# First chunk's weight splits among the gate network's steps, chunk 1's x fetched ahead of w2, and two bias copies moved to other steps

## Chip, cores and metric

One core of a Trainium2 chip runs the whole program in one launch. The metric is the time of an execution on the device in microseconds (us); lower is better. Engines are TensorE (PE in the profile; PEld is its weight load), VectorE (DVE), ScalarE (ACT), GpSimd (POOL) and SyncE (SP, which only issues DMAs here).

## What is computed

Four layers follow one another, each added to its input. The reference, cut to what matters:

```python
x = x + gate_layer(x, cond)      # pairwise sums and differences, scaled by one gate: x + x * gate
x = x + moe(x, cond)             # shared SwiGLU + 8 experts, the best 2 of the router weighted
def step(carry, xw_t):           # LSTM over T = 512 steps, 8 rows, width 256
    A = xw_t + prev_h @ Wh       # gates i, f, o, g
    next_c = f * prev_c + i * g
    next_h = o * jnp.tanh(next_c)
x = x + lstm(x)
def step(h, z_t):                # leaky scan over the same 512 steps
    gate = jax.nn.sigmoid(h @ Wh.T + z_t @ Wz.T + b)
    h_new = jnp.tanh(h * leak + gate * z_t)
x = x + scan(cond, x)
```

The gate layer's inverse undoes its forward transform, so it comes down to x times a gate that `cond` alone sets; the kernel computes x1 = x * (2 + gate) once per chunk.

## The kernel before

Time is cut into 32 chunks of 16 steps (8 rows each, so 128 tokens). The program is a table of steps: every engine runs the same loop, from `BEGIN` to `END`, over steps s of the recurrence, and does in each step the LSTM's step s, the scan's step s - 11 and what the table gives of the other layers' work. A chunk c has its own count, v = s - `base(c)` with `base(c)` = 16 c - 23; "step 17 of a chunk" is v = 17. So three or four chunks are in work in any one step, and while v = 17 or 18 of a chunk runs, the next chunk is at v = 1 or 2 and the one after it is at v = -15 or -14, where its x1 is computed and split. Steps below 0 have no LSTM step; they are the start, in which chunk 0's first layers run alone.

All matmuls are in float16, each with three products: a number is split into a high half and a low half (its rest). A split takes a ScalarE instruction for the high half (line 445 for weights, 459 for x1) and a VectorE one for the low half (`split_low`, line 528), or a GpSimd one for x1 (line 397). `SPLITS` (lines 270 to 290) is the list of the weights' splits with the step of each; it is sorted by that step, and both engines go through it in that order. Weights wait for their DMA, the low half for the high half.

Engines run their instructions in the order written and wait on semaphores. In a step, the order on ScalarE (lines 453 to 513) is: weight splits, x1's split, the GLU's and the experts' activations and x2's split; then the step's tanhs of the gates, the scan and the state (481 to 498); then, at the end, the bias copies. These copies write the LSTM's biases (`ig_seed`, `fo_seed`) into the two PSUM tiles in which the gates of a half chunk (8 steps) are summed; they need the old half's sums to have been read, and `SEED_AT` says in which step of a chunk they stand for each half. TensorE writes the gates' input part on top from v = 20 (`gate_tile`).

A step's recurrence goes: TensorE multiplies `h_both` by Wh, VectorE sums the two halves (`gate_sums`, line 733), ScalarE takes the tanh (481), VectorE computes `parts` (750), from four slices of `cell_gates`, and the cell state, ScalarE its tanh, VectorE the new `h_both` (775), on which TensorE's next step waits. TensorE fills the rest of a step with pieces of the other layers.

At the start (before line 453 and its like) the gate network runs: two small layers on TensorE (line 801), each with `pre` on VectorE (553) and `sig` on ScalarE (451); `two_plus_gate` (563) ends it. Only then x1 of chunk 0 can be formed (line 692). GpSimd, in its own order, then does chunk 0's x1 low half (397), the router's exponential (421), a chain of linked instructions that splits the biases and fills the seeds (`split_biases`, 362 to 388) and chunk 1's x1 low half. SP issues all loads in one row (lines 315 to 328).

Of the kernel before, what the change touches and what calls it, by code (L numbers as in the profile page):

```python
# [7 lines left out]
ALU = mybir.AluOpType  # L8
# [5 lines left out]
KD = D // P  # L14
# [8 lines left out]
SCALE = 256.0  # L23
# [18 lines left out]
def base(c):  # L42
    return STEPS * c - FIRST_UP
# [40 lines left out]
X1_AT, X1_SPLIT_AT, LOGITS_AT, POW_AT, ROUTING_AT = -15, -14, -13, -10, -9  # L84
X2_AT, X2_LOW_AT = 19, (19, 20)

SEED_AT = ((17, 18), (22, 23))
Z_AFTER, SCAN_INPUTS_AFTER, Y_AFTER = PART, PART + 2, LAG + PART + 3
BEGIN, END = base(0) + X1_AT, T - PART + Y_AFTER


def live(s):
# [15 lines left out]
def build(nc, x, cond, vec_cols, L0_W1, L0_W2, router_W, router_b, w1, w3, w2, W1e, W2e,  # L108
          Wx, Wh, bias_rows, lstm_bias_cols, L3_W, out):
    with ExitStack() as ctx:  # L110
# [156 lines left out]


        every = slice(None)
        SPLITS = [("router", router_p, every, every, routerW[:, 0:KD], SCALE, (w_router, 16), BEGIN)]  # L270
        for q in range(SHARED):
            cols, tiles = slice(2 * P * q, 2 * P * (q + 1)), slice(2 * q, 2 * (q + 1))
            SPLITS += [(f"w1_{q}", w1_p, every, cols, w1_sb, SCALE, (w_glu, 32), -38 + q),
                       (f"w3_{q}", w3_p, every, cols, w3_sb, SCALE, (w_glu, 32), -38 + q),
                       (f"w2_{q}", w2_p, tiles, every, w2_sb, SCALE, (w_glu_down, 16), (-21, -19)[q])]
        UP_SPLIT_AT = (0, 2, 4, 6, 7, 9, 10, 11)
        DOWN_SPLIT_AT = (5, 6, 8, 9, 10, 12, 13, 15)
        for e in range(E):
            tiles = slice(KD * e, KD * (e + 1))
            SPLITS += [(f"W1e_{e}", W1e_p, tiles, every, W1e_sb, SCALE, (w_up[e // 2], 16), base(0) + UP_SPLIT_AT[e]),  # L280
# [25 lines left out]
        @block.sync  # L306
        def _(sp):
            def load(dst, src, s):
                sp.dma_start(dst, src).then_inc(s, 16)

            def load_x(c):
                wait(sp, x1_ready, c - 1)
                sp.dma_start(x_in[:, c % 2], x[:, :, TOK * c:TOK * (c + 1)]).then_inc(x_here[c % 2], 16)

            load(gateW1[:, :, :], L0_W1.rearrange("(k p) n -> p k n", p=P), w_gate)
            load(gateW2[:, :, :], L0_W2.rearrange("(k p) n -> p k n", p=P), w_gate)
            load_x(0)
            load(w1_sb[:, :, :], w1.rearrange("(k p) n -> p k n", p=P), w_glu)
            load(w3_sb[:, :, :], w3.rearrange("(k p) n -> p k n", p=P), w_glu)
            load(w2_sb[:, :, :], w2.rearrange("(k p) n -> p k n", p=P), w_glu_down)  # L320
            for n in range(4):
                tiles, experts = slice(2 * KD * n, 2 * KD * (n + 1)), slice(2 * n, 2 * (n + 1))
                load(W1e_sb[:, tiles, :], W1e[experts].rearrange("e (k p) n -> p (e k) n", p=P), w_up[n])
                load(W2e_sb[:, tiles, :], W2e[experts].rearrange("e (k p) n -> p (e k) n", p=P), w_down[n])
            load_x(1)
            load(Wx_sb[:, :, :], Wx.rearrange("(k p) n -> p k n", p=P), w_x)
            load(Wh_sb[:, :, :], Wh.rearrange("(k p) n -> p k n", p=P), w_h)
            load(leakW[:, :, :], L3_W.rearrange("(k p) n -> p k n", p=P), w_leak)

            for s in range(BEGIN, END + 1):  # L330
                for c, v in live(s):
                    if v == X1_AT + 1 and c + 2 < CHUNKS:
                        load_x(c + 2)
                p = part_at(s, Y_AFTER)
                if p is not None:
                    sp.wait_ge(y_ready, p + 1)
                    sp.dma_start(out[:, :, PTOK * p:PTOK * (p + 1)], y[:, p % 2].rearrange("p k t b -> p k (t b)"))\
                        .then_inc(y_stored[p % 2], 16)
            for r in range(2):
                sp.wait_ge(y_stored[r], 16 * PARTS // 2)  # L340

        @block.gpsimd
        def _(pool):
# [46 lines left out]
            for s in range(BEGIN, END + 1):  # L390
# [1 line left out]
                    split_biases()  # L392
                scan = s - LAG
                for c, v in live(s):
                    if v == X1_SPLIT_AT:
                        pool.wait_ge(x1_high, c + 1)
                        pool.tensor_tensor(x1_p[1][:, c % 2], x1T[:, c % 3], x1_p[0][:, c % 2], ALU.subtract)\
                            .then_inc(x1_low, 1)
# [32 lines left out]
        def _(act):  # L431
# [17 lines left out]
            for n in range(2):  # L449
                act.wait_ge(gate_pre, KD * (n + 1))  # L450
                act.activation(sig[:, n], pre[:, n], ACT.Tanh, scale=0.5).then_inc(gate_tanh_ready, 1)

            for s in range(BEGIN, END + 1):
                split_high(s)
# [61 lines left out]
        def _(dve):  # L516
# [33 lines left out]
            for n in range(2):  # L550
# [5 lines left out]
                if n == 0:  # L556
# [2 lines left out]
                                             op0=ALU.add, op1=ALU.mult).then_inc(gate_hid, 1)  # L559
                    dve.wait_ge(cond_ps_ready, 1)  # L560
                    dve.tensor_copy(cond_logits[:, :], up_ps[1][:, 0, 0:E])
                else:
                    dve.tensor_scalar(two_plus_gate[:, :, :], sig[:, 1], 0.5, 2.5, ALU.mult, ALU.add)\
                       .then_inc(two_ready, 1)
# [95 lines left out]
            def early(s):  # L660
# [14 lines left out]
                for c, v in live(s):  # L675
# [12 lines left out]
                    if v == X1_AT:  # L688
                        dve.wait_ge(x_here[c % 2], 16 * (c // 2 + 1))
                        if c == 0:  # L690
# [2 lines left out]
                                          x_in[:, c % 2].rearrange("p k (t b) -> p k t b", b=B),  # L693
                                          two_plus_gate[:, :, :].unsqueeze(2).broadcast_to([P, KD, STEPS, B]),
                                          ALU.mult).then_inc(x1_ready, 1)
                    for q in HID_EARLY_AT:
                        if v == HID_EARLY_AT[q]:
                            glu_hid(c, q, hid).then_inc(glu_done, 1)
# [323 lines left out]
```

## Time and profile before

| what | value |
|---|---|
| median of 3 runs | 1270.94 us (1268.8 to 1271.59) |
| profiled execution: its own time | 1264.95 us |
| profiled execution: span | 1263.2 us |
| TensorE busy | 1202.5 us (95%) |
| VectorE busy | 1140.4 us (90%) |
| ScalarE busy | 761.9 us (60%) |
| GpSimd busy | 387.7 us (31%) |
| first tanh of the recurrence starts at | 60.01 us |

The span runs from the first to the last instruction of the profiled execution; its own time holds what lies around that too. Matmuls are pipelined, so TensorE's busy time says that it has work in flight, not that it runs at its peak. An engine's idle time costs something only where another waits for what comes late.

### The profile page before, as it was taken

How to read it: one execution, taken by the hardware profiler on the slowest of the kernel's cores; microseconds unless marked ns; L12 is line 12 of the kernel's file. 1: busy time of each engine (PE TensorE's matmuls, PEld its weight loads, DVE VectorE, ACT ScalarE, POOL GpSimd, SP SyncE). 2: the span in 40 equal slices, each digit the busy share in tenths (PEclk: the TensorE clock that was granted, in tenths of full speed). 3: DMA queues.
4: the chain of work that ended last, by engine and by line, in shares of the span. 5: the costliest groups of instructions: out<-in, count | busy, mean ns of one | idle time of the engine just before them, and what ended most of it. 6: DMA issues, size and time to landing. Idle time of an engine off the chain costs nothing.

```text
span 1263.2 us, 80845 instructions
## 1 busy us (share of the span) xinstructions
PE 1202.5 (95%) x33316; PEld 1141.3 (90%) x33316; DVE 1140.4 (90%) x6832; ACT 761.9 (60%) x3904; POOL 387.7 (31%) x1311
## 2 busy tenths in 40 slices
PE   3799999999999999999999999999999999999974
PEld 3689999999999999999999999999999999999873
DVE  5889999999999999999999999999999999999863
ACT  3556666666666666666666666666666666666643
POOL 4113333332333333233333322333332333332222
PEclk9999999999999999999999999999999999999855
DMA  9000000000000000000000000000000000000000
GB/s 303 6 7 11 8 13 11 12 13 11 12 9 13 10 13 12 11 13 9 13 10 13 13 10 13 9 12 11 13 12 11 13 9 11 8 9 8 6 8 8
DMA packets 34770, 22.59 MB, mean 18 GB/s; under 512 B 19424, under 2 KB 33376, under 8 KB 34400
## 3 DMA queue, kind: packets, MB, share of 16 engines
q1 hardware_dynamic: 33024, 17.31, 4.8%
q8 instruction: 262, 4.29, 1.5%
q14 instruction: 108, 0.88, 0.2%
q10 hardware_dynamic: 1376, 0.10, 0.1%
HBM read 13.21 MB, written 4.19 MB: 14 GB/s over the span
## 4 chain that ended last, share of the span: by engine, by line
PE 82%; DVE 13%; issue 2%; ACT 1%; POOL 1%; DMA 0%; ACTq 0%; POOLq 0%; DVEq 0%
PE fo_ps L806 19%; PE up_ps L806 18%; PE ig_ps L806 18%; PE tok_ps L806 15%; PE scan_ps L806 12%; DVE gate_sums L733 3%; DVE parts L750 2%; DVE moe_sum L633 1%; DVE gated L760 1%; DVE s_pre L767 1%; DVE hid_hi L647 1%; DVE h_both L775 1%; DVE glu_tmp L640 1%; ACT cell_gates L481 0%; PE tok_ps L801 0%
## 5 line engine op out<-in xcount | busy, mean ns | idle before, releaser
L426 POOL TENSOR_TENSOR s_lo<-s_hist,s_hi 128x16 f16<-128x16 f32 x511 | 128.8, 252 | 769.1 <-ACT s_hist L498 767.3
L481 ACT ACTIVATE cell_gates<-gate_sums 128x48 f32<-128x48 f32 x512 | 125.1, 244 | 244.9 <-DVE gate_sums L733 240.9
L806 PE MATMUL fo_ps<-h_both,Wh_lo 128*128 128x8 f16 x4096 | 251.5, 167 | 20.3 <-DVE h_both L775 18.1
L806 PE MATMUL fo_ps<-h_both,Wh_hi 128*128 128x16 f16 x4096 | 250.3, 169 | 0.0
L806 PEld LDWEIGHTS fo_ps<-h_both,Wh_lo 128*128 128x128 f16 x4096 | 183.5, 96 | 60.3 <-DVE h_both L775 28.6
L733 DVE TENSOR_REDUCE gate_sums<-fo_ps 128x16 f32<-128x32 f32 x1024 | 190.0, 186 | 46.6 <-PE fo_ps L806 42.2
L490 ACT ACTIVATE cell_gates<-gate_sums 128x16 f32<-128x16 f32 x512 | 111.3, 217 | 154.9 <-DVE gate_sums L733 154.9
L806 PE MATMUL up_ps<-x_hi,W1e_hi 128*128 128x128 f16 x1024 | 193.8, 220 | 2.3 <-DVE hid_hi L647 1.8
L806 PE MATMUL up_ps<-x_lo,W1e_hi 128*128 128x128 f16 x1024 | 193.6, 220 | 0.0
L806 PE MATMUL up_ps<-x_hi,W1e_lo 128*128 128x128 f16 x1024 | 193.5, 219 | 0.0
L806 PE MATMUL ig_ps<-h_both,Wh_hi 128*128 128x16 f16 x4096 | 176.5, 169 | 0.0
L806 PEld LDWEIGHTS fo_ps<-h_both,Wh_hi 128*128 128x128 f16 x4096 | 175.3, 96 | 0.0
L806 PE MATMUL ig_ps<-h_both,Wh_lo 128*128 128x8 f16 x4096 | 175.0, 166 | 0.0
L806 PE MATMUL scan_ps<-s_hi,leakW_hi 128*128 128x8 f16 x2048 | 162.6, 166 | 9.5 <-ACT s_hi L497 9.5
L806 PE MATMUL scan_ps<-s_hi,leakW_lo 128*128 128x8 f16 x2048 | 162.3, 166 | 0.0
L806 PE MATMUL tok_ps<-W2e_hi,hid_hi 128*128 128x256 f16 x512 | 139.4, 272 | 3.5 <-issue 2.6
L497 ACT ACTIVATE s_hi<-s_pre 128x16 f16<-128x16 f32 x511 | 111.0, 217 | 49.6 <-DVE s_pre L767 10.1
L806 PE MATMUL tok_ps<-W2e_lo,hid_hi 128*128 128x256 f16 x512 | 139.6, 273 | 0.0
L806 PE MATMUL tok_ps<-W2e_hi,hid_lo 128*128 128x256 f16 x512 | 139.5, 273 | 0.0
L806 PEld LDWEIGHTS ig_ps<-h_both,Wh_lo 128*128 128x128 f16 x4096 | 139.1, 96 | 0.0
L806 PEld LDWEIGHTS ig_ps<-h_both,Wh_hi 128*128 128x128 f16 x4096 | 138.9, 96 | 0.0
L806 PEld LDWEIGHTS scan_ps<-s_hi,leakW_hi 128*128 128x128 f16 x2048 | 126.7, 96 | 10.4 <-ACT s_hi L497 10.4
(169 smaller groups left out, 4528.3 us busy)
## 6 DMA issues: line engine op xcount, KB each, us to landing
x_in<-x_dram SPq DMA_DIRECT2D x32, 128.0 KB, 2.5
out_dram<-y SPq DMA_DIRECT2D x64, 64.0 KB, 2.1
W1e_sb<-W1e_dram SPq DMA_DIRECT2D x4, 512.0 KB, 8.8
W2e_sb<-W2e_dram SPq DMA_DIRECT2D x4, 512.0 KB, 9.2
w_sb<-w_dram SPq DMA_DIRECT2D x3, 512.0 KB, 6.7
Wx_sb<-Wx_dram SPq DMA_DIRECT2D x1, 1024.0 KB, 8.9
Wh_sb<-Wh_dram SPq DMA_DIRECT2D x1, 1024.0 KB, 10.8
gateW<-L_W_dram SPq DMA_DIRECT2D x2, 256.0 KB, 3.3
```

The source lines that it names most:

```text
L426: pool.tensor_tensor(s_lo[:, (scan + 1) % 2], was, s_hi[:, (scan + 1) % 2], ALU.subtract)\
L481: act.activation(now[:, 0:3 * HB], gate_sums[:, s % 2, 0:3 * HB], ACT.Tanh, scale=0.5 / SCALE)\
L490: act.activation(now[:, 4 * HB:5 * HB], gate_sums[:, s % 2, 3 * HB:4 * HB], ACT.Tanh, scale=0.5 / SCALE)
L497: act.activation(s_hi[:, (scan + 1) % 2], s_pre[:, :, :], ACT.Tanh).then_inc(s_hi_ready, 1)
L633: ins = dve.scalar_tensor_tensor(out=moe_sum[:, :], in0=got, scalar=combine[:, c % 2, q - SHARED:q - SHARED + 1], in1=moe_sum[:, :], op0=A ...
L640: dve.scalar_tensor_tensor(out=glu_tmp[:, q, :], in0=gate_tanh[:, q, :], scalar=1.0, in1=up_ps[q][:, 0:2, :].rearrange("p a n -> p (a n)") ...
L647: return dve.scalar_tensor_tensor(out=to[:, (UNITS * c + q) % 3], in0=glu_tmp[:, q, :], scalar=0.5 / SCALE ** 2, in1=up_ps[q][:, 2:4, :].r ...
L733: return dve.tensor_reduce(gate_sums[:, s % 2, to].rearrange("p (j b) -> p j b", b=B), ps[:, :, tiles, at:at + B].rearrange("p a j b -> p ...
L750: dve.scalar_tensor_tensor(out=parts[:, :, :], in0=pairs[:, :, 0:HB], scalar=1.0, in1=pairs[:, :, HB:2 * HB], op0=ALU.add, op1=ALU.mult)\
L760: dve.scalar_tensor_tensor(out=gated[:, :, :], in0=s_gate[:, :, :], scalar=1.0, in1=z[:, scan // PART % 2, :, scan % PART, :], op0=ALU.add ...
L767: dve.scalar_tensor_tensor(out=s_pre[:, :, :], in0=gated[:, :, :], scalar=0.5, in1=leaked[:, :, :], op0=ALU.mult, op1=ALU.add).then_inc(s_ ...
L806: return mm(to, w, a, start=start, stop=True, skip_group_check=True)
```

## The change

`SEED_AT` of the first half goes from (17, 18) to (14, 16). A step `FIRST`, one before `BEGIN`, is added: the router's weights and the first halves of w1 and w3 are split in it, and it is run inside the gate network's code (on ScalarE between the two `sig`, on VectorE behind `cond_logits`). The second halves of w1 and w3 go from step -37 to -35, w2's two parts from -21 and -19 to -31 and -20, and the experts' W1e to earlier steps. Chunk 0's x1 low half moves from GpSimd to VectorE. SP issues chunk 1's x behind w3 and ahead of w2, where it stood behind all expert weights.

```diff
-SEED_AT = ((17, 18), (22, 23))
+SEED_AT = ((14, 16), (22, 23))
...
+FIRST = BEGIN - 1
+GLU_SPLIT_AT, GLU_DOWN_SPLIT_AT = (FIRST, BEGIN + 3), (-8, 3)
+UP_SPLIT_AT = (-10, -5, 2, 4, 6, 7, 9, 10)
+DOWN_SPLIT_AT = (5, 6, 8, 9, 10, 12, 13, 15)
...
-        SPLITS = [("router", router_p, every, every, routerW[:, 0:KD], SCALE, (w_router, 16), BEGIN)]
+        SPLITS = [("router", router_p, every, every, routerW[:, 0:KD], SCALE, (w_router, 16), FIRST)]
...
-            SPLITS += [(f"w1_{q}", w1_p, every, cols, w1_sb, SCALE, (w_glu, 32), -38 + q),
-                       (f"w3_{q}", w3_p, every, cols, w3_sb, SCALE, (w_glu, 32), -38 + q),
-                       (f"w2_{q}", w2_p, tiles, every, w2_sb, SCALE, (w_glu_down, 16), (-21, -19)[q])]
-        UP_SPLIT_AT = (0, 2, 4, 6, 7, 9, 10, 11)
-        DOWN_SPLIT_AT = (5, 6, 8, 9, 10, 12, 13, 15)
+            SPLITS += [(f"w1_{q}", w1_p, every, cols, w1_sb, SCALE, (w_glu, 32), GLU_SPLIT_AT[q]),
+                       (f"w3_{q}", w3_p, every, cols, w3_sb, SCALE, (w_glu, 32), GLU_SPLIT_AT[q]),
+                       (f"w2_{q}", w2_p, tiles, every, w2_sb, SCALE, (w_glu_down, 16), base(0) + GLU_DOWN_SPLIT_AT[q])]
...
             load(w3_sb[:, :, :], w3.rearrange("(k p) n -> p k n", p=P), w_glu)
+            load_x(1)
             load(w2_sb[:, :, :], w2.rearrange("(k p) n -> p k n", p=P), w_glu_down)
...
-            load_x(1)
...
-                    if v == X1_SPLIT_AT:
+                    if v == X1_SPLIT_AT and c > 0:
                         pool.wait_ge(x1_high, c + 1)
...
                 act.activation(sig[:, n], pre[:, n], ACT.Tanh, scale=0.5).then_inc(gate_tanh_ready, 1)
+                if n == 0:
+                    split_high(FIRST)
...
                     dve.tensor_copy(cond_logits[:, :], up_ps[1][:, 0, 0:E])
+                    split_low(FIRST)
...
+                    if v == X1_SPLIT_AT and c == 0:
+                        dve.wait_ge(x1_high, 1)
+                        dve.tensor_tensor(x1_p[1][:, 0], x1T[:, 0], x1_p[0][:, 0], ALU.subtract).then_inc(x1_low, 1)
```

ScalarE in the middle of a chunk, its steps 17 to 19, before (`gate_tanh` opens step 17, the two tanhs of `cell_gates` and those of state and scan follow):

```order
L463 ACTIVATE gate_tanh<-up_ps 128x256
...
L498 ACTIVATE s_hist<-s_pre 128x2x8
L506 ACTIVATE ig_ps<-ig_seed 128x512
L459 ACTIVATE x_hi<-x1T 128x256
L481 ACTIVATE cell_gates<-gate_sums 128x48
...
L511 ACTIVATE fo_ps<-fo_seed 128x512
L477 ACTIVATE x_hi<-x2T 128x2x64 x2
```

The same place with the change, from the end of step 16 (lines are 5 further down):

```order
L503 ACTIVATE s_hist<-s_pre 128x2x8
L516 ACTIVATE fo_ps<-fo_seed 128x512
L468 ACTIVATE gate_tanh<-up_ps 128x256
L486 ACTIVATE cell_gates<-gate_sums 128x48
...
L503 ACTIVATE s_hist<-s_pre 128x2x8
L464 ACTIVATE x_hi<-x1T 128x256
L486 ACTIVATE cell_gates<-gate_sums 128x48
```

No bias copy stands between `s_hist` of step 17 and x1's `x_hi` any more, nor ahead of x2's; `fo_seed` now stands ahead of `gate_tanh`, and `ig_seed` two steps further up.

VectorE at the start, before, from the gate network's first `hid_gate` on (`w_lo` are w1's, w3's and w2's low halves, `x1T` is x1):

```order
L561 COPY cond_logits<-up_ps 128x8
L553 TENSOR_SCALAR pre<-tok_ps,vecs 128x8 x2
L563 TENSOR_SCALAR two_plus_gate<-sig 128x16
L528 SCALAR_TENSOR_TENSOR router_lo<-routerW,router_hi 128x16
L528 SCALAR_TENSOR_TENSOR w_lo<-w_sb,w_hi 128x2x256 x2
L692 TENSOR_TENSOR x1T<-x_in,two_plus_gate 128x256
L528 SCALAR_TENSOR_TENSOR w_lo<-w_sb,w_hi 128x2x256 x2
L725 SCALAR_TENSOR_TENSOR neg_logits<-tok_ps,cond_logits 128x8
```

And with the change:

```order
L566 COPY cond_logits<-up_ps 128x8
L533 SCALAR_TENSOR_TENSOR router_lo<-routerW,router_hi 128x16
L533 SCALAR_TENSOR_TENSOR w_lo<-w_sb,w_hi 128x2x256 x2
L558 TENSOR_SCALAR pre<-tok_ps,vecs 128x8 x2
L569 TENSOR_SCALAR two_plus_gate<-sig 128x16
L698 TENSOR_TENSOR x1T<-x_in,two_plus_gate 128x256
L704 TENSOR_TENSOR x_lo<-x1T,x_hi 128x256
L734 SCALAR_TENSOR_TENSOR neg_logits<-tok_ps,cond_logits 128x8
L533 SCALAR_TENSOR_TENSOR w_lo<-w_sb,w_hi 128x2x256 x2
```

Three splits now stand ahead of the second layer's `pre`, x1's low half is VectorE's, and the other two splits come behind the logits. ScalarE has the matching order: its second `sig` stands behind the three high halves.

## Rows read from the trace of the kernel before

**Rows 1.** The page, part 4: chain that ended last, shares of the span.

```profile
PE 82%; DVE 13%; issue 2%; ACT 1%; POOL 1%; DMA 0%; ACTq 0%; POOLq 0%; DVEq 0%
```

**Rows 2.** Waits of PE, 115 to 1125 us: total us, times, longest.

```profile
PE fo_ps L806 <- DVE h_both L775: 5.1, 28, 0.2
```

**Rows 3.** Two steps, tanh to tanh: length; busy (x) of PE, PEld, DVE, ACT, POOL.

```profile
674.86:677.12 2.26, 2.26 (x71) 2.16 (x68) 2.22 (x14) 1.80 (x9) 0.42 (x3) 1.00 0.20 58
677.12:679.60 2.48, 2.30 (x70) 2.20 (x68) 2.44 (x15) 1.88 (x10) 1.17 (x4) 1.00 0.02 7
```

**Rows 4.** Line 750, whole run: count, ns min/median/max, first and last start.

```profile
L750 DVE SCALAR_TENSOR_TENSOR parts<-cell_gates x512: 184/193/435, 60.3 to 1241.3; 128x32 f32<-128x32 f32 x171
```

**Rows 5.** Timeline of DVE, step with x1's split: start, us, [idle before].

```profile
676.66 0.19 DVE L733 TENSOR_REDUCE gate_sums<-fo_ps 128x16 f32<-128x32 f32 x1
...
677.39 0.43 DVE L750 SCALAR_TENSOR_TENSOR parts<-cell_gates 128x32 f32<-128x32 f32 x1
```

**Rows 6.** Timeline of POOL, the same step.

```profile
676.45 0.22 POOL L428 TENSOR_TENSOR leaked<-s_hist,leak 128x16 f32<-128x16 f32 x1
677.10 0.67 POOL L397 TENSOR_TENSOR x_lo<-x1T,x_hi 128x256 f16<-128x256 f32 x1 [0.43 <-ACT x_hi L459]
```

**Rows 7.** Timeline of PE, the same step's end.

```profile
678.20 0.17 PE L806 MATMUL tok_ps<-router_hi,x_lo 128*128 128x8 f16 x1
678.54 0.26 PE L806 MATMUL fo_ps<-h_both,Wh_lo 128*128 128x8 f16 x4 [0.18 <-DVE h_both L775]
```

**Rows 8.** Timeline of ACT, a chunk's steps 15 (670.17), 17 and 18 (676.62).

```profile
670.17 0.24 ACT L481 ACTIVATE cell_gates<-gate_sums 128x48 f32<-128x48 f32 x1 [0.93 <-DVE gate_sums L733]
...
674.02 0.39 ACT L463 ACTIVATE gate_tanh<-up_ps 128x256 f32<-128x256 f32 x1 [0.27 <-PE up_ps L806]
674.86 0.24 ACT L481 ACTIVATE cell_gates<-gate_sums 128x48 f32<-128x48 f32 x1 [0.46 <-DVE gate_sums L733]
...
676.10 0.58 ACT L506 ACTIVATE ig_ps<-ig_seed 128x512 f32<-128x512 f32 x1
676.62 0.40 ACT L459 ACTIVATE x_hi<-x1T 128x256 f16<-128x256 f32 x1
```

**Rows 9.** Chain in order of time, 8 to 30 us: start, us, what.

```profile
10.94 0.37 DVE pre L553 x2
...
11.33 0.22 ACT sig L451
...
13.48 0.43 DVE x1T L692
...
14.43 1.20 POOL x_lo L397
...
22.69 1.36 POOL ig_seed L387 x4
...
24.29 2.10 POOL fo_seed L387 x4
26.39 0.64 POOL x_lo L397
```

**Rows 10.** Timeline of ACT and DVE at the start.

```profile
11.55 2.17 ACT L445 ACTIVATE w_hi<-w_sb 128x512 f16<-128x512 f32 x4
...
12.27 1.29 DVE L528 SCALAR_TENSOR_TENSOR w_lo<-w_sb,w_hi 128x512 f16<-128x512 f32 x2 [0.34 <-ACT w_hi L445]
...
23.77 0.43 DVE L692 TENSOR_TENSOR x1T<-x_in,two_plus_gate 128x256 f32<-128x256 f32 x1 [2.33 <-DMA x_in<-x_dram]
```

**Rows 11.** Line 733, whole run: count, ns min/median/max, first and last start.

```profile
L733 DVE TENSOR_REDUCE gate_sums<-fo_ps x1024: 177/184/193, 59.6 to 1241.4; 128x16 f32<-128x32 f32 x171
L733 DVE TENSOR_REDUCE gate_sums<-ig_ps x512: 207/225/226, 59.8 to 1240.8; 128x32 f32<-128x64 f32 x171
```

**Rows 12.** Line 309, DMAs of w1 and w3: issue times, time to landing.

```profile
L309 SPq DMA_DIRECT2D w_sb<-w_dram x2: 474/533/592, 2.4 to 3.1; - x2
...
DMA to landing us min/median/max: 5.7/6.2/6.7
```

## Prediction

> **What bounds the kernel now.** I read the page's chain first: 82% of the span is TensorE's own work and 13% VectorE's [rows 1]. Time can therefore be won only where TensorE is made to wait, and VectorE is who makes it wait. So the next view is TensorE's waits. In the stretch from 115 to 1125 us, which is most of the run, there is one kind alone: the first matmul of a step waits for VectorE's `h_both`, 28 times, 5.1 us in all [rows 2]. Twenty-eight is the number of chunks whose x1 is split while the recurrence runs in that stretch (steps 27, 43, ... 459). The table by step shows the price: a step of this kind takes 2.48 us, the one before it 2.26 us, both with about 2.3 us of TensorE work [rows 3].
>
> Why there? The 512 `parts` (line 750) take 193 ns, but up to 435 ns [rows 4]. VectorE's timeline of one such step shows it: `parts` starts at 677.39, as soon as its input is there, and takes 0.43 us [rows 5]. In the same stretch GpSimd computes x1's low half, `x_lo`, from 677.10 for 0.67 us, to 677.77; `parts` ends 0.05 us after it [rows 6]. `parts` reads two operands from SBUF, `x_lo` too. So `parts` is not slow work; it stands still until `x_lo` is through, and the loss of 0.43 - 0.19 = 0.23 us goes down the step's chain into `h_both`. TensorE's last matmul before it starts at 678.20, the first of the next step only at 678.54 [rows 7].
>
> And why does `x_lo` run just then? It needs ScalarE's `x_hi`, which starts at 676.62, straight behind the bias copy `ig_seed` (0.58 us from 676.10) [rows 8]. ScalarE is not the engine that is waited for here; it only sets when GpSimd starts.
>
> The second place is the start, before the recurrence's first step at about 59 us. Its chain goes through the gate network's second tanh (`sig`, 11.33), chunk 0's `x1T` (13.48), its low half on GpSimd (14.43, 1.20 us), then GpSimd's bias chain (its last two groups are `ig_seed` and `fo_seed`) and chunk 1's `x_lo`, which ends at 27.03 [rows 9]. VectorE also stands 2.33 us until chunk 1's x has landed [rows 10].
>
> **The bias copies: what moves.** `ig_seed` of a chunk's first half goes from the end of step 17 to the end of step 14 (steps counted from the chunk's base), `fo_seed` from 18 to 16. Nothing is added or removed.
> 1. In step 18 `x_hi` starts 0.52 us earlier, at 676.10. Its end, 676.50, is then no longer what `x_lo` waits for: GpSimd has `leaked` until 676.67 [rows 6]. So `x_lo` runs from about 676.65 to 677.32. `parts` starts at 677.39. The margin is 0.07 us. What VectorE does under the new `x_lo` are the two gate sums and a GLU product, each with an operand in PSUM; the gate sums have never taken over 226 ns in 1536 executions [rows 11], so I cost that at nothing.
> 2. The gain in a step is 0.23 us if VectorE's chain stays last, 0.18 us (5.1 / 28) if one counts TensorE's idle time alone. The last matmul starts at 678.20 and starts of its neighbours are 0.02 to 0.03 us apart, so TensorE could go on at 678.23; `h_both` would come 0.23 us earlier than 678.54, at 678.31. VectorE stays last, so I take 0.23: 28 x 0.23 = **6.5 us**. Bounds: 0 (the collision stays) and 6.6.
> 3. What the copies meet in their new places. Behind step 14 ScalarE is idle 0.93 us before the next tanh; the copy of 0.58 us fits. Behind step 16 comes `gate_tanh`, with 0.27 us of idle time before it, and after it 0.46 us before the step's tanh [rows 8]. The copy pushes `gate_tanh` by about 0.2 us (its start overlaps the previous instruction by 0.1), which the 0.46 us take up. Cost: 0; if that cover were gone, 0.2 us in each of 31 chunks, 6.2 us. Both copies' waits have been met by then: the tanh of the same step has waited for the same sums.
> 4. In step 19 the two x2 copies no longer stand behind `fo_seed`. They then wait for VectorE's x2; I count nothing.
>
> **The start: what moves.** Chunk 0's first three splits go between the two tanhs of the gate network, its x1 low half from GpSimd to VectorE, chunk 1's x ahead of w2 in SP's queue, and four weight splits to earlier steps.
> 1. The new wait: ScalarE now waits for w1 and w3 before the second tanh. w3 is issued at 3.1 and lands 6.7 us later, at 9.8 [rows 12]. Two high halves, at 2.17 / 4 = 0.54 us each, end at 10.9. VectorE's two low halves, at 1.29 / 2 = 0.65 us each [rows 10], start 0.1 us behind the first and end at 11.8. What is queued behind them is `pre`, which in the run before started at 10.94 [rows 9]: it starts 0.85 us late. `pre` 0.37, `sig` 0.22, `two_plus_gate` about as much: 12.6.
> 2. `x1T` then follows at once, for the splits that stood before it are done: 12.65 to 13.08, against 13.48 [rows 9]. ScalarE's `x_hi` 0.43, then the low half on VectorE, which I price as the like-sized `x1T`, 0.43: ready at 14.0. GpSimd's ended at 15.63. Gain **1.6 us** for the router and for all that GpSimd does behind it.
> 3. GpSimd's bias chain starts 1.6 us earlier, and chunk 1's `x_lo` stands behind it as before. So early x alone brings nothing there: x1 of chunk 1 will be done some 4 us before GpSimd comes to it. But VectorE no longer stands 2.33 us for it and does two weight splits more before it waits for chunk 1's router. Those run beside the bias chain. `fo_seed`, beside VectorE's `x1T` and two splits, took 2.10 us for four, `ig_seed` beside an idle VectorE 1.36 [rows 9]: 0.74 us for three such VectorE instructions, 0.25 each. Before, four of them lie in the chain's stretch, now five: **-0.3 us**.
> 4. Behind chunk 1's router VectorE has two splits fewer to do (2 x 0.65 = 1.3 us) of the 23 that remained. Part of it is lost in a wait for TensorE's next up projection; I take **0.3 us**, bounds 0 and 1.3.
> 5. The x transfer, 128 KB, delays w2 and the expert weights. w1 and w3, 512 KB each, land 1.7 us apart (2.4 + 5.7 and 3.1 + 6.7) [rows 12], so it costs them about 0.4 us. w2's split stands behind five other high halves on ScalarE, 0.54 us each, which hides that; without that cover 0.4 us, once.
>
> **A rule that speaks against it.** In the rows of the start GpSimd lost 0.25 us to each of three VectorE instructions of 0.4 to 0.65 us, less than their length. The Trainium skill, "SBUF — State Buffer", section "Who interferes with whom", says that the two engines share a port pair as an exclusive lock: a VectorE instruction with two SBUF inputs and a GpSimd one that reads SBUF block each other for the whole instruction, and the one that starts first wins. By that rule the five instructions could each stop the bias chain for all of their length. `parts` agrees with it (held to the end of `x_lo`), the start's rows only in part. I take the 0.25 us of the rows for the sum; full lengths are rival C.
>
> **Sum.** 6.5 + 1.6 - 0.3 + 0.3 = 8.1 us. The profiled execution took 1264.95 us and would take 1256.9. The median of the three runs shown is 1270.94, 6 us above it; the same 8.1 us from there give **1262.8 us**.
>
> **Rivals.**
> - *A, as above* (0.72): 1262.8. Its own range is 1261.4 (start 2.9, copies 6.6) to 1266.2 (start as in C, -0.4, copies 5.1).
> - *B, the collision stays* (0.12). If the margin of 0.07 us is eaten, by a later `leaked` or by another GpSimd instruction, or if something else holds `parts`, only the start is won: 1270.94 - 1.6 = 1269.3. For it speaks the narrow margin; against it that the 28 waits are alike, 0.18 us on average and 0.2 the longest [rows 2].
> - *C, the start is eaten* (0.11): each of the five VectorE instructions beside the bias chain stops it for its whole 0.65 us, 3.3 us in all, of which 4 x 0.25 = 1.0 us is in the run before already. The start then gains 1.6 - 2.3 + 0.3 = -0.4 us; 6.5 - 0.4 = 6.1 gives 1264.8. For it speaks `parts`, which was held to the end; against it the 0.74 us of `fo_seed`.
> - *D, slower* (0.05): `x_lo` in its new place stops the gate sums. It would start at 676.65, the first sum at 676.66 [rows 5]; that sum would end 0.05 us after `x_lo`, at 677.37 instead of 676.85, and the second sum, the tanh and the chain behind it would be 0.5 us late. Less the 0.23 us won, that is +0.27 x 28 = 7.6 us, less 1.6 from the start: +6.0, 1276.9. It decides from 0.29 us a step on. Against it stand the sums' rows: never over 226 ns, though GpSimd works in every step [rows 11].
>
> **How the numbers follow.** A measurement of this kernel can tell 0.2%, 2.5 us, from no change. A and C are faster by more; of B a small part. Faster 0.84, within 0.2% 0.11, slower 0.05. The range: below, the largest gain, 9.5 us, and as far as the lowest run lies under the median (2.1), 1259.3; above, C's bound and half of the way into B, 1268.0. A little over one case in ten is left out.
>
> **What would show it.** In the changed kernel's profile: `parts` never over 0.2 us after the start, no TensorE wait for `h_both` between 115 and 1125 us, the step with x1's split at 2.25 us; chunk 0's low half at 14.0, chunk 1's `x_lo` ending about 25.7, the recurrence's first `cell_gates` near 58.4 where it was 60.0. I am wrong if `parts` still reaches 0.43 us (B), if a gate sum exceeds 0.3 us (D), if chunk 1's `x_lo` ends at 27 or later (C), or if steps 15 or 17 of a chunk have become longer by 0.2 us.

## The result, and the profile after

The changed kernel takes **1258.58 us** (median of 4 runs, 1256.48 to 1258.99); the kernel before, beside it, 1270.68 (4 runs, 1268.8 to 1271.59). The ratio is 0.9903, with a 95% interval of 0.9886 to 0.992: 12 us faster, where the prediction had 8.1 and a range that ended at 1259.3.

The profiled execution took 1258.99 us, its span 1257.2. First the page: shares of the engines, TensorE's granted clock in 40 slices, and the chain that ended last.

```profile
PE 1203.2 (96%) x33316; PEld 1145.7 (91%) x33316; DVE 1130.7 (90%) x6833; ACT 758.3 (60%) x3904; POOL 384.6 (31%) x1310
...
PEclk8999999999999999999999999999999999999955
...
PE 90%; DVE 5%; issue 2%; ACT 1%; POOL 1%; DMA 0%; ACTq 0%; POOLq 0%; DVEq 0%
```

VectorE's share of the chain went from 13% to 5% [rows 1]; TensorE's own work now sets nearly all of the time. Its waits between 113 and 1123 us (us in total, times, longest):

```profile
PE fo_ps L815 <- DVE h_both L784: 0.2, 1, 0.2
```

One is left of 28 [rows 2]. `parts` (now line 759) and the gate sums (now 742), over the whole run (count, ns min/median/max):

```profile
L759 DVE SCALAR_TENSOR_TENSOR parts<-cell_gates x512: 182/192/194, 59.9 to 1235.4; 128x32 f32<-128x32 f32 x171
```

```profile
L742 DVE TENSOR_REDUCE gate_sums<-fo_ps x1024: 175/183/193, 59.2 to 1235.5; 128x16 f32<-128x32 f32 x171
L742 DVE TENSOR_REDUCE gate_sums<-ig_ps x512: 206/224/226, 59.4 to 1234.8; 128x32 f32<-128x64 f32 x171
```

The longest `parts` is 194 ns where it was 435 [rows 4]; the gate sums, under which `x_lo` now runs, are as they were [rows 11]. The same two steps as in [rows 3] (length; busy time of PE, PEld, DVE, ACT, POOL, in brackets the instructions; granted clock; last the DMA engines' busy share and GB/s):

```profile
670.58:672.82 2.24, 2.24 (x71) 2.14 (x68) 2.20 (x14) 1.27 (x7) 0.84 (x3) 1.00 0.20 59
672.82:675.07 2.25, 2.25 (x71) 2.21 (x68) 2.21 (x15) 1.47 (x9) 0.71 (x4) 1.00 0.04 7
```

The second, with x1's split, took 2.48 and takes 2.25; TensorE is busy in all of it. GpSimd's and VectorE's timelines show why (start, us):

```profile
672.34 0.67 POOL L400 TENSOR_TENSOR x_lo<-x1T,x_hi 128x256 f16<-128x256 f32 x1
```

```profile
673.10 0.19 DVE L759 SCALAR_TENSOR_TENSOR parts<-cell_gates 128x32 f32<-128x32 f32 x1
```

`x_lo` is through at 673.01, 0.09 us before `parts` starts; in [rows 5, 6] it ran over it.

The copies in their new places, on ScalarE ([idle before, and what ended it]):

```profile
664.87 0.58 ACT L511 ACTIVATE ig_ps<-ig_seed 128x512 f32<-128x512 f32 x1
665.89 0.24 ACT L486 ACTIVATE cell_gates<-gate_sums 128x48 f32<-128x48 f32 x1 [0.44 <-DVE gate_sums L742]
...
668.14 0.24 ACT L486 ACTIVATE cell_gates<-gate_sums 128x48 f32<-128x48 f32 x1 [0.37 <-DVE gate_sums L742]
...
669.37 0.58 ACT L516 ACTIVATE fo_ps<-fo_seed 128x512 f32<-128x512 f32 x1
...
670.58 0.24 ACT L486 ACTIVATE cell_gates<-gate_sums 128x48 f32<-128x48 f32 x1 [0.33 <-DVE gate_sums L742]
```

The tanhs (line 486) still wait for VectorE's sums, not for ScalarE.

The start, on VectorE and GpSimd ([idle before, and what ended it]):

```profile
12.50 0.42 DVE L698 TENSOR_TENSOR x1T<-x_in,two_plus_gate 128x256 f32<-128x256 f32 x1
13.41 0.43 DVE L704 TENSOR_TENSOR x_lo<-x1T,x_hi 128x256 f16<-128x256 f32 x1 [0.48 <-ACT x_hi L464]
```

```profile
25.07 0.66 POOL L400 TENSOR_TENSOR x_lo<-x1T,x_hi 128x256 f16<-128x256 f32 x1
```

Chunk 0's low half is there at 13.84 (it was 15.63), chunk 1's at 25.73 (27.03) [rows 9]. The first gate tanh, though, starts only at 59.66, where it was at 60.01. In VectorE's timeline the end of the start shows a gap:

```profile
54.99 0.74 DVE L664 TENSOR_TENSOR hid_lo<-hid,hid_hi 128x256 f16<-128x256 f32 x2
59.20 0.19 DVE L742 TENSOR_REDUCE gate_sums<-fo_ps 128x16 f32<-128x32 f32 x1 [3.47 <-PE fo_ps L815]
```

VectorE has done all its splits and waits 3.47 us for TensorE, whose granted clock had fallen. This is the view of the whole argument below: stretches of the trace with the granted clock (the number behind the five busy times).

```profile
54.90:58.30 3.40, 3.32 (x33) 2.92 (x34) 0.83 (x4) 0.43 (x2) 0.00 (x0) 0.50 0.00 0
...
785.40:788.80 3.40, 3.40 (x74) 3.40 (x71) 2.51 (x17) 1.51 (x9) 1.09 (x4) 0.51 0.02 5
...
1154.00:1157.40 3.40, 3.40 (x74) 3.40 (x71) 2.52 (x16) 1.54 (x9) 1.17 (x4) 0.50 0.02 5
```

Between 35 us and the run's tail TensorE ran three times at its lower level (1.2 instead of 2.4 GHz) in this one execution. The profiled execution of the kernel before had no such drop in that stretch, only the tail (the second row):

```profile
34.00:1190.00 1156.00, 1141.69 (x31937) 1086.60 (x31934) 1081.50 (x6512) 719.76 (x3703) 355.41 (x1198) 1.00 0.04 11
1194.00:1262.00 68.00, 42.92 (x1198) 38.41 (x1195) 36.87 (x238) 27.62 (x163) 16.75 (x72) 0.50 0.03 7
```

So the two profiled executions are only 6 us apart (1264.95 and 1258.99), while the medians are 12 apart. The prediction rested on a profile that was 6 us faster than the median of its own kernel, and the runs had to say why.

### The profile page after: what moved, and what is told of

Same layout as the page of the kernel before. It is cut to its first block, busy times and chain, and to the rows that moved or that the text cites. A ratio compares the mean times of both kernels' runs of the same rounds, so it can differ in the third digit from the quotient of the medians.

```text
span 1257.2 us, 80845 instructions
## 1 busy us (share of the span) xinstructions
PE 1203.2 (96%) x33316; PEld 1145.7 (91%) x33316; DVE 1130.7 (90%) x6833; ACT 758.3 (60%) x3904; POOL 384.6 (31%) x1310
## 4 chain that ended last, share of the span: by engine, by line
PE 90%; DVE 5%; issue 2%; ACT 1%; POOL 1%; DMA 0%; ACTq 0%; POOLq 0%; DVEq 0%
PE fo_ps L815 20%; PE up_ps L815 20%; PE ig_ps L815 19%; PE tok_ps L815 17%; PE scan_ps L815 14%; DVE gate_sums L742 1%; DVE moe_sum L639 1%; DVE gated L769 1%; PE tok_ps L902 1%; DVE s_pre L776 0%; DVE parts L759 0%; ACT cell_gates L486 0%; DMA router_bias<-router_b_dram 0%; DVE h_both L784 0%; DVE hid_lo L664 0%
```

## Experiments

Two theories at first. **Collision and start**: the change gains what the rows show, 6.5 us from `parts` and 1 to 2 from the start. **Clock**: the wait that goes, 0.18 us of idle TensorE in each chunk, also made the granted clock fall in a part of the chunks; that is the rest. Every run lists the mean granted clock of its execution, so the second can be counted, if roughly: the mean takes in the start and the tail, and the low clock of the start is not recorded in every trace. The first profile and that of the start alone print 1.00 at 26.5 to 28 us, while TensorE's matmuls of 128 columns start there 0.107 us after one another; at 41.6 us of the first profile it is 0.056. Each job (a set of runs on one chip) also ran the kernel before, 17 to 29 times; the ratios are to those runs.

### The kernel before, as its own control

> The kernel before, unchanged. Theory 1 (the clock): its profiled execution of 1264.95 us was one with an undisturbed TensorE clock, and the runs at 1270.7 us lose some 6 us to stretches at half clock. Then single executions of this same kernel spread over 1265 to 1271 us, and the slow ones show a lower granted clock than 0.972. Theory 2 (a fixed cost without the profiler): all timed runs lie at 1270 to 1271 us with the same granted clock as the profiled one, and the profile alone is short.

Measured: 1270.19 us (12 runs, 1267.62 to 1271.98), ratio 0.9989 [0.9978, 1.0], mean clock over the runs 0.964; the runs of before in the same job 1271.46 and 0.962. A second copy, later:

> The kernel before once more as its own control, in one job with the filled kernels: 1270 to 1271.5, clock 0.961 to 0.964 (the first copy: 1270.19, 0.964).

Measured: 1271.14 (12 runs, 1267.01 to 1273.79), ratio 1.0006 [0.9991, 1.0021], mean clock 0.963 (before beside it 1270.56 and 0.9635). What follows: two sets of runs of one kernel differ by up to 1.4 us, and 1264.95 is lower than any of the 24 runs of the copies. Part of that is lost ahead of the first step: its gate tanh starts at 64.1 us in the trace of the first copy and at 61.7 in that of the second, where the first profile has 60.01 (count, ns, first and last start between 50 and 66 us):

```profile
L481 ACT ACTIVATE cell_gates<-gate_sums x1: 243/243/243, 64.1 to 64.1; 128x48 f32<-128x48 f32 x1
```

```profile
L481 ACT ACTIVATE cell_gates<-gate_sums x2: 245/245/245, 61.7 to 64.0; 128x48 f32<-128x48 f32 x2
```

The rest comes later. The profile of the second copy shows what the first profile had not:

```profile
829.80:832.29 2.49, 2.31 (x71) 2.21 (x68) 2.45 (x15) 1.88 (x10) 1.18 (x4) 1.00 0.00 0
832.29:834.54 2.25, 2.25 (x68) 2.11 (x66) 2.19 (x15) 1.23 (x8) 1.07 (x4) 1.00 0.03 7
834.54:836.83 2.29, 2.29 (x78) 2.21 (x75) 2.18 (x14) 1.51 (x8) 0.98 (x4) 1.00 0.04 7
866.74:869.22 2.48, 2.30 (x70) 2.20 (x68) 2.44 (x15) 1.87 (x9) 1.17 (x4) 1.00 0.02 7
869.22:872.24 3.02, 3.02 (x68) 3.02 (x65) 2.19 (x15) 1.35 (x8) 1.24 (x4) 0.52 0.00 0
872.24:874.75 2.51, 2.51 (x78) 2.48 (x76) 2.19 (x14) 1.63 (x9) 0.81 (x3) 0.89 0.03 7
```

These are steps 18, 19 and 20 of a chunk, twice. Both begin with a step of x1's split, 2.31 us of TensorE work in 2.49, or 2.30 in 2.48. In the first chunk nothing follows. In the second the clock falls right behind it, and steps 19 and 20 take 3.02 + 2.51 instead of 2.25 + 2.29: **0.99 us** for one drop. Between 75 us and the tail this execution has three, one of them twice as long:

```profile
237.90:241.30 3.40, 3.40 (x74) 3.40 (x71) 2.57 (x18) 1.52 (x9) 1.09 (x4) 0.50 0.00 0
...
719.20:726.00 6.80, 6.80 (x147) 6.61 (x144) 4.68 (x29) 3.28 (x18) 2.08 (x7) 0.50 0.04 10
...
869.40:872.80 3.40, 3.40 (x74) 3.40 (x71) 2.57 (x18) 1.49 (x9) 1.06 (x4) 0.50 0.00 0
```

From 75 to 1180 us every drop, here and in every profile of this study, begins within 0.3 us of the start of a chunk's step 19, and with one exception straight after a step of x1's split. The exception is in the changed kernel's own profile: 785.4 fits, but at 1154.0 no x1 is split any more; TensorE has 2.17 us of work in the 2.24 us of the step ahead of it.

### The copies alone, the start alone, both

The copies alone (the kernel before with one line changed):

```diff
-SEED_AT = ((17, 18), (22, 23))
+SEED_AT = ((14, 16), (22, 23))
```

> Only the two bias copies moved. My sum gives 6.5 us: 0.23 us in each of 28 steps, parts (line 750) never over 0.2 us and no wait of TensorE for h_both in mid-run. If the copies are worth more than the collision, over 9 us. If the collision is not what cost, 0.

Measured: 1258.73 (6 runs, 1258.05 to 1262.38), ratio 0.9911 [0.9894, 0.9927], **11.3 us** (9.3 to 13.5), mean clock 0.968. No `parts` is over 0.2 us, no wait of TensorE is left between 115 and 1125 us. The rows account for 28 x 0.23 = 6.5 us; nearly 5 more came with them.

The start alone is the changed kernel with that line set back:

> Only the start changed, bias copies as before. My sum gives 1.6 us; the collision of parts with x_lo is still there 28 times. If the start is where the gain beyond my sum comes from, 5 to 6 us; if the half clock from 54.9 to 58.3 us seen in the changed kernel is what the earlier start brings with it, 0 to 0.5 us.

Measured: 1267.47 (12 runs, 1265.56 to 1271.28), ratio 0.9973 [0.9962, 0.9984], 3.4 us (2.0 to 4.8); against the copy of the kernel before in the same job, 2.7. Mean clock 0.963; the collision is whole, `parts` up to 430 ns, 26 waits of TensorE. And both, the changed kernel again:

> The whole change once more on the same chip: ratio 0.990 as before. If the parts add up, its gain is the sum of the two runs above; if the median is reached by an undisturbed clock, the faster executions show a higher granted clock than the slower ones.

Measured: 1258.05 (5 runs, 1256.86 to 1258.33), ratio 0.9897 [0.9881, 0.9913], mean clock 0.970. Within these five the clock does not order the times (1256.86 at 0.968, 1257.41 at 0.972). So the copies carry most of the gain; the two alone add up to 14.7, the whole to 13.1, within their intervals.

### Is it the collision?

Half of the collision put back into the changed kernel, by a memset on GpSimd ahead of `x_lo`; nothing that is computed changes:

```diff
+        pad = sb("pad", [P, 384])
...
+                        if c > 2:
+                            pool.memset(pad[:, :], 0.0)
```

> The changed kernel with one GpSimd instruction more per chunk: a write of 384 elements ahead of x1's low half (from chunk 3 on), so that x_lo starts about 0.45 us later, where it ran before the change; the bias copies stay where the change put them. Theory 1 (the collision of parts with x_lo is what cost): parts reaches 0.43 us in 28 steps again, 6.5 us come back at an undisturbed clock, and more stretches at half clock come back with them: 1268 to 1271 us in all, mean granted clock 0.963 as before the change. Rival (the copies in their old steps cost by themselves): 1258 to 1260 us.

Measured: 1264.66 (median of 5 runs, 1259.55 to 1265.45; a sixth, at 2409.83, is left out), ratio 0.9929 [0.9902, 0.9955], mean clock 0.966. That lies between the two forecasts: three runs are at 1264.7 to 1265.5 with clocks of 0.961 to 0.964, two at 1259.55 and 1260.27 with 0.970 and 0.972. The memset takes 0.42 us, less than the 0.52 by which the change had advanced `x_hi`, and `parts` reaches 321 ns, not 435:

```profile
L762 DVE SCALAR_TENSOR_TENSOR parts<-cell_gates x512: 184/192/321, 59.6 to 1241.0; 128x32 f32<-128x32 f32 x171
```

The step became 0.12 us longer, and TensorE is idle for 0.07 us of it, not 0.18:

```profile
640.69:643.06 2.37, 2.30 (x71) 2.20 (x68) 2.33 (x15) 1.47 (x8) 1.08 (x4) 1.00 0.02 7
```

At most 28 x (0.321 - 0.193) = 3.6 us of `parts` came back, but 6.1 us of time (against 1258.58, from another job). The copies stayed where the change had put them, so time came back without moving them.

The other way round: the kernel before, with the copies left where they were, but ScalarE's high half of x1 placed ahead of `ig_seed` at the end of step 17 (from chunk 3 on):

```diff
-                    if v == X1_SPLIT_AT:
+                    if v == X1_SPLIT_AT and c <= 2:
...
+                for c, v in live(s):
+                    if v == X1_SPLIT_AT - 1 and c > 2:
+                        act.wait_ge(x1_ready, c + 1)
+                        act.activation(x1_p[0][:, c % 2], x1T[:, c % 3], ACT.Copy).then_inc(x1_high, 1)
```

> The kernel before, bias copies in their old steps 17 and 18; only ScalarE's x1 copy (from chunk 3 on) goes from the start of step 18 to the end of step 17, ahead of ig_seed. Theory 1: x_lo runs 0.5 us earlier, the collision is gone, and the time is that of the copies alone: 1257 to 1260 us. Rival (the copies' steps matter): 1268 to 1271 us.

Measured: 1259.48 (6 runs, 1257.17 to 1262.34), ratio 0.9908 [0.9887, 0.993], mean clock 0.9695, `parts` at most 194 ns. An earlier `x_hi` without any moved copy brings the same 11.7 us. What the moved copies do for a step is to let `x_lo` end ahead of `parts`; no further effect of theirs shows in these times.

### Is the rest the clock, and does it follow the wait?

If TensorE works through its wait, the collision and the step's 2.48 us stay, and only the clock can gain. First with the twelve small matmuls of the router done three times over, from chunk 3 on (the last time counts; nothing that is computed changes):

```diff
+                for again in range(3 if c > 2 else 1):
```

> The kernel before, the router's six matmuls done three times (from chunk 3 on; the same sums, written anew): 12 small matmuls more in the step in which TensorE waits 0.3 us for h_both. The collision stays. Theory of the clock (the wait in that step is what the drops to half clock follow): the collision's 6.5 us stay, drops in mid-run become rare, mean granted clock 0.967 or more, 1266 to 1268 us. Rival (drops have nothing to do with that wait): 1270 to 1273 us, clock 0.962.

Measured: 1267.38 (12 runs, 1265.17 to 1273.73), ratio 0.998 [0.9964, 0.9995], mean clock 0.965, the time as expected and the clock under the expected 0.967. The wait is gone, 28 long `parts` are not. The gain, 2.5 us, is hardly more than the control's 1.4, so it was taken once more:

> The kernel before with three routers from chunk 3 on (its first run: 1267.38, clock 0.965), once more beside the wide filling and the control. Theory: 2 to 4 us under the copy of the kernel before in this job, clock above it by 0.002 to 0.005. Rival: within 1 us and 0.001 of the copy.

Measured: 1267.98 (12 runs, 1265.36 to 1272.66), ratio 0.9991 [0.9976, 1.0006], mean clock 0.966; 3.2 us under the copy of the kernel before in this job, but by the interval not told from no change. Its trace has TensorE busy in all of the step, and still one drop of 6.8 us, at 532.1, straight behind such a step. With matmuls of 256 columns in place of the small ones it is clear:

```diff
+                if c > 2:
+                    for again in range(2):
+                        add(tok_ps[:, 0:D], x1_p[0][:, c % 2, again], w2_p[0][:, 0, :], start=True)
```

> Kernel before, with two matmuls more (128x256, about 0.11 us each by the spacing of such) ahead of each router from chunk 3 on, so that TensorE works through its wait of 0.18 us; their result is overwritten by the router, so nothing that is computed changes. parts still collides with x_lo 28 times; step 2 stays at 2.48 us or becomes 0.03 longer. Theory (TensorE's idle 0.18 us makes the clock fall in a part of the executions): median granted clock of the runs 0.967 to 0.970 as with the changed kernel, time 1264.5 to 1267. Rival (the drops do not come from the wait, but from where a chunk of 36.92 us puts its weak step): clock as that of the copy of the kernel before in this job, within 0.001, time 1269.5 to 1272.

Measured: 1267.29 (12 runs, 1265.72 to 1269.55), ratio 0.9982 [0.997, 0.9995]. By the ratio that is 2.3 us (0.6 to 3.8); the median lies 3.9 under the copy's (1271.14) and 3.3 under that of before. Its mean clock is 0.968, no run below 0.966, where 8 of the 12 runs of the copy are at 0.963 or less. The time missed the expected 1267 by 0.3, the clock is the theory's. The trace of its two steps, then of nearly the whole run:

```profile
675.30:677.55 2.25, 2.25 (x71) 2.15 (x68) 2.21 (x14) 1.79 (x9) 0.41 (x3) 1.00 0.23 66
677.55:680.03 2.48, 2.48 (x72) 2.39 (x70) 2.44 (x15) 1.88 (x9) 1.18 (x4) 1.00 0.00 0
...
64.00:1190.00 1126.00, 1123.77 (x31612) 1071.97 (x31609) 1055.22 (x6425) 702.29 (x3657) 351.50 (x1194) 1.00 0.04 11
```

```profile
L750 DVE SCALAR_TENSOR_TENSOR parts<-cell_gates x512: 184/193/431, 60.6 to 1242.0; 128x32 f32<-128x32 f32 x171
```

The step is as long as in [rows 3], `parts` as long as in [rows 4]; TensorE has 2.48 us of work in it instead of 2.30, and between 64 and 1190 us the clock does not fall. (This execution, 1265.72 us, is the fastest of the twelve; the others have no trace.) **More work for TensorE made the kernel 2 to 4 us faster** (2.3 by the ratio, 3.3 and 3.9 by the medians).

Two controls. The small matmuls, twelve more of them, in step 15, in which TensorE does not wait:

```diff
+                if q == 8 and part == 0 and c > 2:
+                    for again in range(2):
+                        for h in range(KD):
+                            for x_part, w_part in ((0, 0), (0, 1), (1, 0)):
+                                add(tok_ps[:, 0:E], x1_p[x_part][:, c % 2, h], router_p[w_part][:, h],
+                                    start=(h == 0 and x_part == w_part))
```

> Kernel before, with twelve small matmuls more for TensorE in a step in which it does not wait (the step v=15 of every chunk above 2, ahead of the down projection of unit 8; their result is overwritten, so nothing that is computed changes). The collision of parts with x_lo stays: 28 waits for h_both of about 0.2 us. Theory (the drops of TensorE's granted clock follow the wait itself): nothing is cured, time about that of the kernel before or up to 1 us above it, 1270.5 to 1272.5, mean granted clock of the runs within 0.001 of that of the kernel before in this job. Rival (any additional TensorE work cures the drops, so the gain of the filled wait says nothing about the wait): 1267 to 1268.5, clock higher by 0.003 as with the filled wait.

Measured: 1281.81 (6 runs, 1279.21 to 1283.93), ratio 1.0083 [1.0066, 1.0101], mean clock 0.9575. Both expectations missed: I had priced the added work at nothing, but where TensorE does not wait every matmul counts. Step 15 in this trace:

```profile
681.11:683.61 2.50, 2.50 (x74) 2.38 (x74) 2.23 (x15) 1.51 (x8) 0.64 (x3) 1.00 0.03 7
```

2.50 us where it was 2.25, 28 x 0.25 = 7.0 us of the 10.6. The other 3.6 go with a lower clock, six drops in the profile, each of them in step 19 again and none in step 15. So work in another step cures nothing. But a longer chunk with the same wait had more drops than the kernel before; that left a rival: a chunk's length decides. The changed kernel, made longer in step 15 by two wide matmuls, tests it:

```diff
+                if q == 8 and part == 0 and c > 2:
+                    for again in range(2):
+                        add(tok_ps[:, 0:D], x1_p[0][:, c % 2, again], w2_p[0][:, 0, :], start=True)
```

> The changed kernel, with the same two matmuls in step 15 of each chunk from 3 on, ahead of the down projection of unit 8, where TensorE does not wait; overwritten too. A chunk becomes 36.69 + 0.21 to 0.24 = 36.92 us long as in the kernel before, and TensorE waits nowhere. Theory: the clock stays at 0.967 to 0.970, time 1258.5 + 28 x 0.22 = 1264.5 (1263.5 to 1266). Rival (the length of a chunk decides on the drops): clock 0.962 to 0.964, time 1267 to 1270.

Measured: 1263.26 (6 runs, 1262.32 to 1264.71), ratio 0.9955 [0.9939, 0.9971], mean clock 0.969. Step 15 became 0.17 us longer:

```profile
668.14:670.56 2.42, 2.42 (x64) 2.28 (x64) 2.24 (x15) 1.51 (x8) 0.64 (x3) 1.00 0.03 7
```

1258.6 + 28 x 0.17 = 1263.4: the work at its price, and in this trace no drop between 75 us and the tail. At nearly the old chunk length, without the wait, the clock stays up. The rival falls.

So the mean clock of the kernels, as far as it can be trusted, goes by the wait: 0.9575 to 0.964 where TensorE waits 0.18 us in each chunk (the copies, the start alone, early x alone, the work in step 15), 0.965 to 0.966 with the wait filled by small matmuls or, with the memset, shortened to 0.07 us, 0.9665 to 0.970 where there is none or where it is filled by wide ones.

### The start: what of it counts

Chunk 1's x ahead of w2, alone, in the kernel before:

```diff
+            load_x(1)
             load(w2_sb[:, :, :], w2.rearrange("(k p) n -> p k n", p=P), w_glu_down)
...
-            load_x(1)
             load(Wx_sb[:, :, :], Wx.rearrange("(k p) n -> p k n", p=P), w_x)
```

> Kernel before with one edit of the start alone: chunk 1's x fetched ahead of w2. Theory (the prediction's third step of the start: GpSimd's bias chain sets when x1 of chunk 1 is used): VectorE's stall of 2.33 us goes, but chunk 1's x_lo still ends at 27.0 +- 0.3 us and the first cell_gates tanh stays at 60 to 62 us; time 1270 to 1271.5, a gain of 0 to 0.5 us. Rival (VectorE's stall is on the way to the first step): first tanh 58 to 59, time 1268.5 to 1270.

Measured: 1270.52 (12 runs), ratio 0.9998 [0.9987, 1.0009]: nothing. VectorE no longer stands for the DMA [rows 10], but chunk 1's `x_lo` on GpSimd is where it was; it ends at 27.90, a little later than expected, behind the bias chain's last group (the first gate tanh, at 63.7 us, is later than expected too; the clock is low from 41.5 to 45.5 and from 58.5 to 62.5 us of that trace):

```profile
25.91 1.35 POOL L387 TENSOR_SCALAR fo_seed<-bias_cols 128x64 f32<-128x64 f32 x4
27.23 0.67 POOL L397 TENSOR_TENSOR x_lo<-x1T,x_hi 128x256 f16<-128x256 f32 x1
```

Then that chain is what to move. The changed kernel with `split_biases` eight steps later:

```diff
-                if s == base(0):
+                if s == base(0) + 8:
```

> The changed kernel with GpSimd's bias chain 8 steps later, behind chunk 1's x_lo and exponential. If the bias chain is what ends the start's wait, as the chain of waits has it: chunk 1's x_lo ends at about 21.6 instead of 25.7 us, and the recurrence starts 2 to 3.5 us earlier: 1255 to 1256 us. If VectorE's splits bind the start by then: under 1 us, 1257.5 to 1258.5.

Measured: **1254.95** (5 runs, 1253.28 to 1255.36), ratio 0.9866 [0.9845, 0.9888]. Once more, in one job with the changed kernel:

> The changed kernel once more, beside the next kernel on the same chip: 1257.5 to 1259, ratio 0.990.

> The changed kernel with GpSimd's bias chain begun eight steps later in the program's order, once more, in one job with the changed kernel. Theory (the bias chain stood ahead of chunk 1's x_lo on GpSimd, and that ends the start): 1254 to 1255.5, 3 to 4 us under the changed kernel, first tanh 55 to 56. Rival (the first run met a luckier clock): 1257 to 1258.5, within 1 us of the changed kernel.

Measured: the changed kernel 1258.66 (5 runs, 1258.0 to 1260.0), ratio 0.9906 [0.9889, 0.9923]; with the later chain 1256.2 (5 runs, 1253.47 to 1256.6), ratio 0.9878 [0.986, 0.9896]. The medians differ by 2.5 us in this job, less than expected; over both times the kernel with the later chain lies 2 to 4 us under the changed one. Its first gate tanh stands at 57.1, later than expected (58.9 in the changed kernel's trace of the job; 55.4 in the trace of the first run with the later chain); GpSimd's timeline:

```profile
23.00 1.00 POOL L400 TENSOR_TENSOR x_lo<-x1T,x_hi 128x256 f16<-128x256 f32 x1 [4.18 <-ACT x_hi L464]
25.27 2.02 POOL L424 TENSOR_TENSOR exp_neg<-euler,neg_logits 128x8 f32<-128x8 f32 x1 [1.28 <-DVE neg_logits L734]
27.26 0.20 POOL L375 TENSOR_TENSOR bias_factor<-pick 128x1 f32<-128x1 bf16 x1
```

Chunk 1's `x_lo` ends at 24.0, 1.7 us earlier than in the changed kernel's first profile, because GpSimd has nothing to do ahead of it. It is the best version of the study.

## Why the prediction was right, and where it was wrong

- *The copies, step 1 (the new place of `x_lo`)*: right. It ran from 672.34 to 673.01 with `parts` at 673.10: a margin of 0.09 us, predicted 0.07. No gate sum was touched (226 ns at most), so rival D fell; rival B fell with the longest `parts` of 194 ns. The rule cited from the Trainium skill ("SBUF — State Buffer", "Who interferes with whom") says that two-input VectorE work and GpSimd's reads exclude each other; the collision half put back (321 ns) and taken away by another edit agree with it.
- *Step 2 (28 x 0.23 = 6.5 us, bounds 0 and 6.6)*: right as to the steps, 2.48 to 2.25 in the trace. **This is the term that was mis-sized, by its upper bound**: the copies alone brought 11.3 us. Each step was priced at its own 0.23 us and no more. In the runs TensorE's 0.18 us of idle time in it also cost a fall of the clock behind some of these steps, 0.99 us for a short one; filling that idle time alone gave 2.3 us (0.6 to 3.8).
- *Step 3 (the copies' new steps cost nothing)*: right. ScalarE's timeline has `ig_seed` ahead of step 15's tanh and `fo_seed` ahead of step 17's; from tanh to tanh step 15 takes 668.14 - 665.89 = 2.25 us, step 17 2.24 (the row above; 2.26 in [rows 3]), and 0.44 and 0.33 us of idle time are left. The copies without the collision, and the collision's cure without moved copies, take the same time (1258.73 and 1259.48).
- *The start, steps 1 and 2*: right, 13.84 for the 14.0 predicted; step 3 too, chunk 1's `x_lo` ended at 25.73 for 25.7, with early x alone bringing nothing. So rival C fell. What it gives at the first gate tanh was predicted as 1.6 us (58.4); the start alone has 58.4, the changed kernel's profile 59.66, with a drop of the clock in it, its second and third 58.7 and 58.9. By time the start alone gave 3.4 us (2.0 to 4.8), or 2.7 against the copy. Somewhat more than predicted: the 1.6 us were counted from 60.0, but the nine traces with the old start have 59.8 to 64.1, on average 61.4, and the six with the new one 58.4 to 59.7, on average 59.1. How much of these 2.3 us is the clock in the start, the runs do not tell.
- *The sum, "the same 8.1 us from there"*: here it failed. The 8.1 were read from an execution with an early first step and, from there to the tail, no drops, and carried to a median of executions that started later and had drops, as if the 6 us between 1264.95 and 1270.94 had nothing to do with what was changed. Taken where they were read, they fit: 1264.95 - 8.1 = 1256.9 was forecast for such an execution, and the one run of the changed kernel at the same mean clock of 0.972 took 1257.41.

The account of the 12 us: 6.5 for the collision, by the rows; 2 to 3.4 for the start; 2 to 4 for the clock, measured with the wait filled and everything else left. Together 10.5 to 13.9; the intervals of the single terms (0.6 to 3.8, 2.0 to 4.8) are as wide as the terms.

What stays open: why the clock falls behind some of the chunks' waits and not behind all, and why it still falls once or twice in some executions of kernels that wait no more (again in step 19, and not in the traces of the copies alone, the early `x_hi`, the wide filling and the longer chunk) or have it filled by small matmuls. So the wait makes the falls more frequent; idle time of TensorE in that step is not all that decides on one.

## What to carry to other kernels

Ahead of any sum, set the profiled execution's time, its mean clock and its first step against the other runs: where it is faster than all of them, find out what the others have that it has not, since the change may act on just that. A short wait of TensorE that recurs is worth more than its length if the clock falls behind it, and filling it, here with two matmuls of 256 columns, shows how much: 2 to 4 us. And of two engines that cannot work at once, move the one that has room, here by starting `x_hi` 0.5 us earlier.

## What was not expected of the hardware

- A wait of 0.18 us, once in a chunk of 37 us, was followed in a few chunks of an execution by a fall of the granted clock from 2.4 to 1.2 GHz. A drop of 3.4 us cost 0.99 us, more than five of the waits.
- Twelve small matmuls in such a wait raised the mean clock from 0.963 to 0.965 or 0.966, two of 256 columns to 0.968. By the clock it counts what fills the wait; the times (1267.38 and 1267.98, 1267.29) do not tell the fillings apart.
- The runs end with some 70 us at the lower clock (68 us with 42.92 us of TensorE's work in the kernel before's row above); no run tried to fill that.
